# Expert tiles of a two-layer gated cross-attention kernel, given out in three groups as the routing becomes known

### What does this kernel compute?

```
x = x + tanh(g_xattn[1]) * attention_16_heads(layernorm(x), ctx)
xf = layernorm(x)                          # 2048 tokens
gates = xf @ gate_w + gate_b               # 8 experts
scores, idx = top_k(gates, 2); g = softmax(scores)
out = sum over the 2 choices: g * (gelu(xf @ w1[e] + b1[e]) @ w2[e] + b2[e])
x = x + tanh(g_ffn[1]) * out
```

### What does the change do?

The tiles are given out in three groups, PHASES = ((0, 5), (5, 2), (7, 16)). The first five are whole tiles (256 rows of one expert) that batches 0 to 5 already fill, the next two are filled with batch 6, the other 16 come from all batches. So:

- The counts are also taken after batches 5 and 6 (`KNOWN`), and `begin_tiles` runs three times: for group 0 in step 7, for group 1 in step 8, for group 2 after the second tile. Each time it is 17 instructions, on 5, 2 or 16 tiles.
- The routing of batch s-2 is now finished within step s: gates in slot 0, bias in slot 1, `top_two` in slot 3, ranks in slot 11, places in slot 13. PE's turning of the sums in slot 2 waits for the bias, as both use bank 7. POOL does `choose` ahead of `fourth_norm` and sorts batch s-2 at the end of its turn.
- SP loads the weights of four tiles once the attention is done, waits for batches 0 to 5 only, loads rows; it waits for batch 6 ahead of tile 5 and for batch 7 ahead of tile 7.
- PE does turn_tokens and hidden of tiles 0 and 1 in step 8, slot 10, ahead of turning batch 7's normalised rows (slot 16). Gates of batch 7 come after output(0), its ranks after output(1). DVE follows; POOL sorts batch 6 after `fourth_norm` of batch 7, and batch 7 between scatter(0) and scatter(1).
- Turned rows use bank 6 alone and outputs bank 5 alone; bank 4 takes the gates and ranks of batch 7.
- The softmax of the choices runs after the last tile. Several one-use semaphores become counts of another (`ident_set` is now the fifth of `p_zero`, and so on); POOL sets four more small constants.

The diff, cut to its core:

```diff
@@ SP
+            sp.wait_ge(sem("attended"), 4 * BATCH)
             sp.wait_ge(sem("tiles_set"), 2)
             for n in range(WB):
                 load_weights(n)
             for i in range(2):
-                sp.wait_ge(sem(f"rows_sorted{i}"), 64 * (BATCH // 2))
+                sp.wait_ge(sem(f"rows_sorted{i}"), 64 * 3)
             for n in range(4):
                 load_rows(n)
             for n in range(4, NT):
+                if n == PHASES[1][0]:
+                    sp.wait_ge(sem("tiles_set"), 4)
+                    sp.wait_ge(sem("rows_sorted2"), 64)
+                if n == PHASES[2][0]:
+                    sp.wait_ge(sem("tiles_set"), 6)
+                    sp.wait_ge(sem("rows_sorted3"), 64)
                 load_rows(n)
                 load_weights(n)
@@ POOL
-                fourth_norm(Step(0, n - 1, BATCH))
                 if 2 <= n < BATCH:
                     choose(pool, n - 2)
-                if n >= 3:
-                    sort_rows(n - 3)
-            sort_rows(BATCH - 2)
-            sort_rows(BATCH - 1)
+                fourth_norm(Step(0, n - 1, BATCH))
+                if n >= 2:
+                    sort_rows(n - 2)
             for n in range(NT):
                 scatter(n)
+                if n == 0:
+                    sort_rows(BATCH - 1)
@@ ACT
+                    if is_step(s, BATCH) and k == 4:
+                        act.activation(gelu_first[:, :], eps[:, 0:1], ACT.Gelu)
+                    if is_step(s, BATCH) and k == 15:
+                        gelu_tile(0)
-            act.wait_ge(sem("top_gap"), 1)
-            act.activation(soft[:, 1, :], soft[:, 0, :], ACT.Exp).then_inc(sem("top_exp"), 1)
-            act.activation(gelu_first[:, :], eps[:, 0:1], ACT.Gelu)
-            for n in range(NT):
+            for n in range(1, NT):
+                gelu_tile(n)
+            act.wait_ge(sem("top_gap"), 1)
+            act.activation(soft[:, 1, :], soft[:, 0, :], ACT.Exp).then_inc(sem("top_exp"), 1)
@@ DVE, step_c
+                    if s.valid and s.n >= 2 and k == 1:
+                        add_gate_bias(s.n - 2, bank[7][:, 0:16])
+                    if is_step(s, BATCH) and k == 0:
+                        add_gate_bias(BATCH - 2, bank[0][:, 0:16])
+                        top_two(BATCH - 2)
+                        choose(dve, BATCH - 2)
-                    if is_step(s, BATCH) and k == 2:
-                        find_place(BATCH - 3, bank[0][:, 16:32])
-                        add_gate_bias(BATCH - 2, bank[0][:, 0:16])
                     if is_step(s, BATCH) and k == 5:
-                        top_two(BATCH - 2)
-                        choose(dve, BATCH - 2)
+                        find_place(BATCH - 2, bank[1])
+                    if s.valid and s.n >= 2 and k == 3:
+                        top_two(s.n - 2)
+                    if s.valid and s.n >= 2 and k == 13:
+                        find_place(s.n - 2, bank[7])
+                    if is_step(s, BATCH - 1) and k == 14:
+                        begin_tiles(0)
                     if is_step(s, BATCH) and k == 12:
-                        find_place(BATCH - 2, bank[1][:, 0:16])
-                    if s.valid and s.n >= 2 and k == 13:
-                        wait(dve, sem("ranked"), s.n - 2)
-                        add_gate_bias(s.n - 2, bank[7][:, 0:16])
-                        if s.n >= 3:
-                            find_place(s.n - 3, bank[7][:, 16:32])
-                        top_two(s.n - 2)
+                        take_tokens(0)
+                        take_tokens(1)
+                        begin_tiles(1)
@@ DVE, tiles
-                dve.tensor_copy(xg_t[n % 2][:, :], bank[6 + n % 2][:, 0:SLOT]).then_inc(sem("xg_t_ready"), 1)
+                dve.tensor_copy(xg_t[n % 2][:, :], bank[6][:, 0:SLOT]).then_inc(sem("xg_t_ready"), 1)
             for n in range(NT):
                 if n + 2 < NT:
                     take_tokens(n + 2)
                 weigh(n)
+                if n == 0:
+                    add_gate_bias(BATCH - 1, bank[4][:, 0:16])
+                    top_two(BATCH - 1)
+                    choose(dve, BATCH - 1)
+                    ...
+                if n == 1:
+                    find_place(BATCH - 1, bank[4][:, 16:40])
+                    begin_tiles(2)
+            shares()
@@ PE, step_c
+                    if s.valid and s.n >= 2 and k == 0:
+                        project_gates(s.n - 2, bank[7][:, 0:16])
+                    if is_step(s, BATCH) and k == 0:
                         pe.wait_ge(sem("s_maxed"), 16 * BATCH)
                         project_gates(BATCH - 2, bank[0][:, 0:16])
-                        rank_choices(BATCH - 3, bank[0][:, 16:32])
-                    if is_step(s, BATCH) and k == 10:
-                        rank_choices(BATCH - 2, bank[1][:, 0:16])
+                    if is_step(s, BATCH) and k == 3:
+                        rank_choices(BATCH - 2, bank[1])
                     if s.valid and s.n >= 2 and k == 11:
                         pe.wait_ge(sem("x3_done"), o.n + 1)
-                        project_gates(s.n - 2, bank[7][:, 0:16])
-                        if s.n >= 3:
-                            rank_choices(s.n - 3, bank[7][:, 16:32])
+                        rank_choices(s.n - 2, bank[7])
+                    if is_step(s, BATCH) and k == 10:
+                        ...
+                        turn_tokens(0)
+                        hidden(0)
+                        turn_tokens(1)
+                        hidden(1)
                     if o.valid and k == 2:
                         pe.wait_ge(sem("av_ready"), o.n + 1)
                         wait(pe, sem("xt_ready"), o.n)
+                        if s.n < BATCH:
+                            wait(pe, sem("gates_ready"), s.n - 1)
@@ PE, tiles
-                if n >= 2:
-                    pe.wait_ge(sem("y_ready"), n - 1)
+                wait(pe, sem("y_ready"), n)
-                        ins = mm(bank[4 + n % 2][:, i * P:(i + 1) * P], hid[n % 2][:, ch, i * P:(i + 1) * P],
+                        ins = mm(bank[5][:, i * P:(i + 1) * P], hid[n % 2][:, ch, i * P:(i + 1) * P],
-            project_gates(BATCH - 1, bank[2][:, 0:16])
-            rank_choices(BATCH - 1, bank[3][:, 0:16])
-            turn_tokens(0)
-            hidden(0)
-            turn_tokens(1)
             for n in range(NT):
-                if n + 1 < NT:
+                if n and n + 1 < NT:
                     hidden(n + 1)
                 if n + 2 < NT:
                     turn_tokens(n + 2)
                 output(n)
+                if n == 0:
+                    project_gates(BATCH - 1, bank[4][:, 0:16])
+                if n == 1:
+                    rank_choices(BATCH - 1, bank[4][:, 16:40])
```

More of the change, by code:

```diff
@@ L203, in flamingo @@
         before = sb("before", [P, EXPERTS, EXPERTS])
+        count = sb("count", [P, len(PHASES), EXPERTS])
+        whole = sb("whole", [P, 4, EXPERTS])
+        used = sb("used", [P, EXPERTS])
+        eights = sb("eights", [P, EXPERTS])
+        count_sum = sb("count_sum", [P, EXPERTS, EXPERTS])
+        ends = sb("ends", [P, EXPERTS + 1])
+        base = sb("base", [P, EXPERTS + 1])
+        past = sb("past", [P, 2, NT, EXPERTS])
+        passed = sb("passed", [P, 3, NT])
+        tile_expert = sb("tile_expert", [P, NT], U32)
+        tile_place = sb("tile_place", [P, NT], U32)
         zeros = sb("zeros", [P, ZEROS])
@@ L602, in _ @@
             widen_v(Step(0, 1, BATCH))
+            pool.iota(eights[:, :], pattern=[[TOK // SLOT, EXPERTS]], base=0, channel_multiplier=0,
+                      allow_small_or_imprecise_dtypes=True).then_inc(sem("moe_set"), 1)
+            pool.iota(used[:, :], pattern=[[TOK // SLOT, EXPERTS]], base=0, channel_multiplier=0,
+                      allow_small_or_imprecise_dtypes=True).then_inc(sem("moe_set"), 1)
+            pool.memset(ends[:, :], 0.0).then_inc(sem("moe_set"), 1)
+            pool.memset(base[:, :], 1000.0).then_inc(sem("moe_set"), 1)
             pool.iota(eidx[:, :], pattern=[[1, EXPERTS]], base=0, channel_multiplier=0,
@@ L1082, in scale_down @@
                 if k == 0:
[L1083 removed]
+                    dve.wait_ge(sem("v_sig"), 9)
                 else:
@@ L1246, in top_two, with find_place @@
                        .then_inc(sem("picked"), 1)
-            def find_place(b, ranks):
+            def find_place(b, found):
                 tiles = slice(2 * b, 2 * b + 2)
@@ L1254, in find_place @@
                     dve.tensor_tensor(picked[:, tiles, k, :], pick[:, tiles, k, :],
-                                      ranks.rearrange("p (i e) -> p i e", e=EXPERTS), ALU.mult)\
+                                      found[:, 0:16].rearrange("p (i e) -> p i e", e=EXPERTS), ALU.mult)\
                        .then_inc(sem("rank_step"), 1)
+                if b in KNOWN:
+                    dve.tensor_copy(count[:, KNOWN.index(b), :], found[:, 16:24]).then_inc(sem("counted"), 1)
```

(19 more changed lines are left out.)

173 lines of the change are left out of this document (94 added, 79 removed).

### What did one profiled run look like?

One profiled execution on the slowest core, in us unless ns is written; L12 is line 12 of the kernel. 1 busy time (PEld: TensorE's weight loads), 2 busy tenths in 40 slices (PEclk: granted clock), 3 DMA queues, 4 the chain that ended last, 5 costly groups with the idle time before them and its releaser, 6 DMA issues.

```text
span 431.4 us, 7415 instructions
## 1 busy us (share of the span) xinstructions
PE 314.6 (73%) x2347; PEld 255.4 (59%) x2347; DVE 259.7 (60%) x836; ACT 197.0 (46%) x394; POOL 162.0 (38%) x285
## 2 busy tenths in 40 slices
PE   2478885442577899999999998941079999999400
PEld 1367774112335678878887786631059999999400
DVE  5647886698865879798888987344022222222152
ACT  1136663557524666656666565611034444444100
POOL 4241111711726010331635436447304454455522
PEclk9969996575555999999999999975569999999955
DMA  7336644552100111011111110001725778875071
GB/s 195 135 122 243 271 148 67 67 103 59 27 9 2 36 34 25 20 25 24 43 29 46 28 37 20 8 25 51 246 63 178 227 235 239 236 236 169 37 237 55
DMA packets 30618, 43.76 MB, mean 101 GB/s; under 512 B 5075, under 2 KB 24086, under 8 KB 30198
## 3 DMA queue, kind: packets, MB, share of 16 engines
q1 hardware_dynamic: 25798, 35.71, 29.0%
q0 software_dynamic: 3008, 6.23, 4.5%
q10 hardware_dynamic: 1776, 1.38, 1.0%
HBM read 21.99 MB, written 15.01 MB: 86 GB/s over the span
## 4 chain that ended last, share of the span: by engine, by line
PE 39%; issue 18%; POOL 17%; DVE 14%; DMA 7%; ACT 2%; DVEq 1%; SPq 0%; POOLq 0%; ACTq 0%
PE bank L1371 35%; POOL y_rows L642 10%; DMA k_all<-k_hi 3%; DVE nmax L1149 2%; POOL sorted_rows L595 2%; POOL k_all L311 2%; DVE x L1342 2%; DMA sorted_rows<-token_row,place 1%; DMA y_in<-y_rows 1%; DVE xn L896 1%; POOL x L536 1%; PE bank L1609 1%; PE bank L1397 1%; DVE q_st L1169 1%; DMA x<-in_x 1%
## 5 line engine op out<-in xcount | busy, mean ns | idle before, releaser
L816 ACT ACTIVATE probs<-bank 128x512 f32<-128x512 f32 x128 | 71.0, 596 | 40.2 <-PE bank L1371 40.0
L1149 DVE TENSOR_REDUCE nmax<-bank 128x2 f32<-128x512 f32 x128 | 82.2, 682 | 7.9 <-PE bank L1371 7.1
L831 ACT ACTIVATE hid<-bank,wbuf 128x256 f32<-128x256 f32 x92 | 39.6, 474 | 60.2 <-PE bank L1371 60.2
L642 POOL DMA_INDIRECT y_rows<-yout,to_row x46 | 44.0, 957 | 57.0 <-DVE yout L1331 49.6
L1371 PE MATMUL bank<-q_st,k_quad 128*128 128x256 f32 x256 | 55.6, 306 | 0.7 <-ACT probs L816 0.7
L1371 PE MATMUL bank<-k_quad,q_st 128*128 128x256 f32 x256 | 53.7, 297 | 2.9 <-DVE nmax L1149 1.8
L1371 PEld LDWEIGHTS bank<-q_st,k_quad 128*128 128x128 f32 x256 | 38.2, 190 | 14.3 <-ACT probs L816 8.7
L1371 PE MATMUL bank<-xg_t,wbuf 128*128 128x256 f32 x184 | 45.5, 392 | 1.2 <-DVE xg_t L1315 0.6
L1371 PE MATMUL bank<-wbuf,hid 128*128 128x128 f32 x368 | 44.7, 275 | 0.0
L1371 PEld LDWEIGHTS bank<-k_quad,q_st 128*128 128x128 f32 x256 | 40.7, 198 | 5.2 <-DVE nmax L1149 2.7
L1371 PEld LDWEIGHTS bank<-wbuf,hid 128*128 128x128 f32 x368 | 42.9, 192 | 0.1
(11 more groups left out here) (226 smaller groups left out, 602.3 us busy)
## 6 DMA issues: line engine op xcount, KB each, us to landing
wbuf<-in_moe_pack SPq DMA_DIRECT2D x23, 578.0 KB, 4.1
sorted_rows<-zeros SPq DMA_DIRECT2D x15, 572.0 KB, 4.2
k_quad<-k_all SPq DMA_DIRECT2D x64, 48.0 KB
xg<-sorted_rows SPq DMA_DIRECT2D x23, 132.0 KB, 3.5
ctx_in<-in_ctx SPq DMA_DIRECT2D x8, 128.0 KB, 3.0
x<-in_x SPq DMA_DIRECT2D x4, 256.0 KB, 4.6
k_all<-k_hi SPq DMA_DIRECT2D x16, 64.0 KB
k_all<-k_lo SPq DMA_DIRECT2D x16, 64.0 KB
```

Of the source, the lines that this page charges most:

```text
L642: pool.indirect_dma_start(out=y_rows[:, :], out_offset=bass.IndirectOffsetOnAxis(ap=to_row[n % 4][:, i:i + 1], axis=0), in_=yout[n % 3][:, ...
L816: act.activation(probs[quad % 2][:, j, :, :], bank[2 + j % 2][:, :] .rearrange("p (r s) -> p r s", r=2), ACT.Exp, scale=SC1)\
L831: act.activation(hid[n % 2][:, ch, :], bank[ch][:, 0:SLOT], ACT.Gelu, bias=wbuf[n % WB][:, B1P + ch:B1P + ch + 1]).then_inc(sem("gelued"), 1)
L1149: dve.tensor_reduce(nmax[m.par][:, gp, qt, :, j], bank[QUERY_BANKS[u % 3]][:, :].rearrange("p (r s) -> p r s", r=2), AX.X, ALU.max, negate ...
```

### How fast was the old version?

| what | us |
|---|---|
| median of the three runs (lowest, highest) | 432.61 (431.93, 434.27) |
| the profiled execution | 433.37 |
| its span in the trace | 431.4 |
| around the span | 2.0 |

### Faster or slower?

Change in run time: -3.1%.

| | before | after |
|---|---|---|
| median of four runs each (lowest, highest), us | 432.48 (431.93, 434.27) | 420.17 (415.5, 421.51) |
| ratio after to before, 95% interval | | 0.9689 [0.9649, 0.9729] |
| the profiled execution, us | 433.37 | 421.51 |
| its span, us | 431.4 | 419.8 |

The kernel is 12.3 us faster by the medians. 416.6 was forecast, and 420.17 lies inside the range of 411 to 424.

A forecast was written before the change was run, and what follows sets the result against it. PE was taken to bound stage C and the tile stage, with an idle hole between. Terms -19.75 + 0.4 + 0.6 + 1.7 + 1.0 = -16.05 us took 433.37 to 417.3, or 416.6 at the median; range 411 to 424.

The forecast's parts named there:

- The gain's cause: Hole after the attention: tiles starting there are a gain, first rows reaching PE 22.75 us sooner after the attention.
- The turn of a step: Stage C, steps 2 to 7: PE waits 1.1 us for the gate bias, partly relieved; loss 3 us, bounds 0 and 6.6.
- The first rows: After the attention: SP issues rows near 290 behind four weight loads; PE gains 19.75 us, stage C's loss included.
- I take 294.5, nearer the second: First rows reach PE at 294.5, between 292.2 if they load alone and 295.7 if they cannot pass the weights.
- From the rows to output(0): Step 8: the same 8.05 us as before, plus 0.4 for turning batch 7's normalised rows ahead of output(0).
- the clock rising during tile 0: Sign expected in the changed profile: PE's clock goes up during the first tile, after its rows arrive at 293 to 296.
- Inside the tile stage: Early tiles: moved gates and ranks cost 0.6 us, waits 1.7 ahead of hidden(4) and 1.0 ahead of output(4).
- No wait at tiles 5 and 7: Tile stage: batch 6 sorted some 15 us before PE needs it; tile 7's rows land at 15.9, wanted at 16.5.
- The single bank: Even stretch of tiles: one output bank costs nothing, bias done 0.45 us after an output, bank rewritten 1.78 after.
- At nothing: Items forecast to cost no time: softmax after the last tile, four POOL constants, merged semaphores, one output bank.
- Rival 4: Tile stage: single banks couple PE to late scatters, 1.1 us a tile, kernel slower at 436; chance 0.05.
- Rivals 1 to 3: PE waits absorbed, 411, chance 0.14; batch 7 late, 420.6, chance 0.12; DVE bounds stage C, 420.2, chance 0.07.

The follow-up runs named there:

- second trace: The changed kernel profiled again without any edit, on the chip of a later follow-up run; 419.06 us, 0.9667 of the kernel before.
- the run without the waits: Changed kernel with DVE adding the gate bias ahead of the query shift in slot 0, not behind it; 413.07 us, 0.9526 of the kernel before.

### Why was the prediction right, and where not?

**The gain's cause: right.** The rows of six batches start the tiles 21.9 us sooner after the attention, against 22.75 forecast.

**The turn of a step: right in cause, place, size and split.** Six waits of some 0.96, 1.1 forecast, released by the gate bias. In the second trace of the same kernel the distances between the turns of the sums (slot 2 of successive steps) show a loss of 1.55 up to step 2, 0.46 to 0.49 up to each of steps 3 to 6, 0.16 up to step 7: 3.6 in all, less 0.25 up to step 8; 3 was forecast. A distance holds the relief at the end of the one step and the wait in slot 2 of the next, so that the forecast has 1.0 for the first, which is without relief, 0.45 for each of the next four and 0.1 for the last. Only the first was off. Of its 1.55 the run without the waits keeps 0.43 (17.08 us up to step 2, 16.65 in the kernel before): up to step 2 the gate products come on top, and from there on they only change place. The relief is there too: PE's wait of 0.88 in step 6 is 0.17 in the second trace, and those of 0.51 ahead of it are gone.

```profile
267.09 0.50 PE L1419 MATMUL bank<-k_quad,q_st 128*128 128x256 f32 x2 [0.17 <-DVE nmax L1172]
```

The 1.6 more in the first trace is the fall of the clock, which the prediction did not have.

**The first rows: what stands in front of them decides.** The step "I take 294.5, nearer the second" was 0.86 too early, counted from the attention's end. The prediction's sum with the rows behind the weights gave 11.5 us from there; the traces of the same kernel show 11.14 and 11.40, and two weight loads less in front make the rows 2.5 sooner. In the first trace the last weights, issued at 289.9, land 6.2 later, and the first rows, issued at 291.80, land 4.7 later, 0.4 behind them, though they are the smaller load (132 against 578 KB). The rule that the prediction named, of DMA: Bandwidth & Descriptors in the Trainium skill (section Queues, rings and completion order), is that of ring order; the trace agrees. No run was made to set it apart from loads that share the rate, which would also gain from fewer weights in front.

**From the rows to output(0): wrong.** "In step 8 PE is as thinly used as before, so the same 8.05" took the length of a stretch at two clock levels over to another place. It was 10.24, as hidden(1) ran at the lower level too; the products of no use took it to 6.00. The sign "the clock rising during tile 0" was wrong likewise: it rose at the end of hidden(1). The term was mis-sized by 1.8 us, the second largest part of the miss after the 2.2 by which the first rows came later.

**Inside the tile stage: right in the waits, in the total partly by luck.** 3.17 us for 3.3. Output(2) starts at 314.98, and 1.79 after an output's start stands the next hidden product in the even stretch (330.54 - 328.75): hidden(4) came 1.36 later than that, 1.7 was forecast. Counted in the same way output(4) lost 1.04, behind scatter(1) as said; 1.0 was forecast. The moved gates and ranks took 0.44 for 0.6, and some 0.3 in slightly longer products, which the prediction did not have, makes up for what the terms fell short. No wait at tiles 5 and 7: PE turns tile 7 6.2 us after its rows were issued (322.33 to 328.54). The first rows, behind four weight loads, took 4.7 to land; by that length 1.5 us were to spare, 0.6 by the forecast.

**The single bank: right in the even stretch, missed at the end.** "At nothing" holds while another tile's 1.78 us of hidden product stand between two outputs. Ahead of the last output there is none: 0.78. The rule of Perfetto Trace Analysis in the Trainium skill (section Matmuls), that independent groups rotate through banks, is borne out at the late scatter and at the end, 0.8 us each, and not in the even stretch. Rival 4 didn't come: no landing was late there.

**Rivals 1 to 3.** The waits were not absorbed (1). Batch 7 was not late (2). In stage C the waits at the end of steps 2 to 6 were relieved, so DVE did not become its bound (3).

The miss of 4.45 us in the profiled executions is 2.17 in the first rows (1.31 of it up to the attention's end, where the fall of the clock alone took 1.6), 1.79 up to output(0), 0.78 at the last output, less 0.29 elsewhere. The larger misses all go one way. The range held them, but its slow end was made of other terms: neither the lower clock in tile 1 nor the last output was among them, and that much of the hit is luck.

### What carries over to other kernels?

When work is pulled into a hole, the duration of its first pieces is not that of the old trace: read which clock level they ran at there, and what PE does just ahead of them in the new place. Where an instruction gets a new waiter, look at what stands in front of it in its own queue; here two DVE instructions in the other order gave 7 us. And a wait that is taken away by moving its cause one tile on is worth nothing if the next barrier in line, here a scatter behind four sorting DMAs, stands a microsecond behind it.

### What was not expected of the hardware?

Products that compute nothing made the kernel some 5 us faster. With nine of them in the gaps of step 8 the granted clock stayed at 1.00 up to the first rows and beyond; without them it was at 0.50 from 290 us on.

The clock's rise differs between the kernels. In the kernel before, after 18.47 us in which PE did nothing, hidden(1) ran at the upper level 6 us after the first rows:

```profile
318.00:320.00 2.00, 1.72 (x6) 0.94 (x4) 0.24 (x1) 1.05 (x3) 0.00 (x0) 0.53 0.29 68
320.00:322.00 2.00, 1.72 (x8) 1.57 (x9) 1.16 (x7) 0.95 (x3) 0.00 (x0) 1.00 0.00 0
```

In the changed kernel and in every edit of it without the products, hidden(1) took 3.75, though the instructions from the first rows on are the same up to it and the idle time ahead is only 1.2 to 3.3 us. Why the rise comes later there is open; no run was made for it.
